# f32 front and f32 queries in an attention and expert kernel, with more filler matmuls ahead of the experts

**Profile.** How to read it: one execution, slowest core, us unless ns; L and a number is a source line. 1 busy time by engine, 2 the same in 40 slices (tenths; PEclk the granted TensorE clock), 3 DMA queues, 4 the chain that set the end, 5 groups by cost and what they waited for, 6 DMA issues and landing times.

```text
span 299.2 us, 4472 instructions; the slowest of 8 cores (295.7 to 299.2 us)
## 1 busy us (share of the span) xinstructions
PE 283.1 (95%) x1467; PEld 231.8 (77%) x1467; DVE 195.9 (65%) x435; ACT 194.2 (65%) x392; POOL 203.6 (68%) x214
## 2 busy tenths in 40 slices
PE   6699899989999998999999999999999999978996
PEld 4476587758888886788888878887888788658995
DVE  3687875784578657875686578668657417347563
ACT  3695696548666855785677568756866797634552
POOL 3388396437787754978777877776888979713553
PEclk9999999999999999999999999999999999999887
DMA  7701710000000000300000000000000000000000
GB/s 167 243 2 43 231 70 2 0 0 0 2 0 0 3 1 0 97 37 0 2 1 0 0 3 0 0 3 0 0 2 0 0 3 0 1 0 0 3 2 18
DMA packets 2405, 7.02 MB, mean 23 GB/s; under 512 B 525, under 2 KB 1230, under 8 KB 2254
## 3 DMA queue, kind: packets, MB, share of 16 engines
q1 hardware_dynamic: 1806, 6.53, 7.4%
q10 hardware_dynamic: 576, 0.20, 0.3%
HBM read 6.60 MB, written 0.13 MB: 22 GB/s over the span
## 4 chain that ended last, share of the span: by engine, by line
PE 82%; DVE 6%; ACT 3%; DMA 3%; issue 3%; POOL 2%; ACTq 0%; DVEq 0%; POOLq 0%
PE score L1047 10%; PE score L1049 10%; PE score L1048 10%; PE o_ps L1047 9%; PE o_ps L1049 9%; PE o_ps L1048 9%; PE misc L1118 7%; DMA early<-in_wq_t 3%; PE misc L1181 2%; PE misc L1180 2%; PE o_ps L1069 2%; DVE part_max L797 1%; PE misc L1078 1%; PE misc L1047 1%; PE misc L1104 1%
## 5 line engine op out<-in xcount | busy, mean ns | idle before, releaser
L495 POOL TENSOR_TENSOR p_lo<-p,p_hi 128x512 fp32r<-128x512 f32 (+1 forms) x116 | 150.6, 1302 | 56.9 <-ACT p_hi L574 47.4
L573 ACT ACTIVATE p<-score 128x512 f32<-128x512 f32 (+1 forms) x120 | 72.3, 602 | 68.3 <-PE score L1049 68.0
L797 DVE TENSOR_REDUCE part_max<-misc 128x1 f32<-128x464 f32 (+1 forms) x128 | 76.4, 636 | 29.6 <-PE misc L1118 27.3
L574 ACT ACTIVATE p_hi<-score 128x512 fp32r<-128x512 f32 (+1 forms) x120 | 71.7, 598 | 0.0
L1047 PE MATMUL o_ps<-p_hi,keys_split 128*128 128x512 f32 (+1 forms) x120 | 49.0, 408 | 0.4 <-POOL p_lo L495 0.3
L1047 PE MATMUL score<-g_hi,keys_split 128*128 128x512 f32 (+1 forms) x120 | 47.8, 398 | 1.1 <-DVE g_hi L808 1.0
L1049 PE MATMUL score<-g_lo,keys_split 128*128 128x512 f32 (+1 forms) x120 | 47.4, 395 | 0.0
L1049 PE MATMUL o_ps<-p_lo,keys_split 128*128 128x512 f32 (+1 forms) x120 | 47.4, 395 | 0.0
L1048 PE MATMUL o_ps<-p_hi,keys_split 128*128 128x512 f32 (+1 forms) x120 | 47.2, 393 | 0.0
L1048 PE MATMUL score<-g_hi,keys_split 128*128 128x512 f32 (+1 forms) x120 | 47.2, 393 | 0.0
L1118 PE MATMUL misc<-keys_split,g_hi 128*128 128x464 f32 x96 | 34.2, 408 | 1.2 <-DVE projections L764 1.0
(11 more groups left out here) (231 smaller groups left out, 477.0 us busy)
## 6 DMA issues: line engine op xcount, KB each, us to landing
early<-in_units SPq DMA_DIRECT2D x2, 960.0 KB, 5.6
early<-in_units SPq DMA_DIRECT2D x1, 1536.0 KB, 7.5
early<-in_ctx SPq DMA_DIRECT2D x2, 384.0 KB, 5.7
early<-in_wv SPq DMA_DIRECT2D x1, 512.0 KB, 7.3
early<-in_wo_t SPq DMA_DIRECT2D x1, 512.0 KB, 9.3
early<-in_wk_t SPq DMA_DIRECT2D x1, 448.0 KB, 10.0
early<-in_wq_t SPq DMA_DIRECT2D x1, 448.0 KB, 10.5
x_in<-in_x SPq DMA_DIRECT2D x1, 128.0 KB, 2.2
```

Source lines behind the costliest of these rows:

```text
L495: nc.gpsimd.tensor_tensor(p_lo[0:k, n % RP, :], p32[0:k, n % R32, :], p_hi[0:k, n % RP, :].bitcast(F32), ALU.subtract).then_inc(lows_done, 1)
L573: nc.scalar.activation(p32[0:k, n % R32, :], score[0:k, n % SBANKS, :], ACT.Exp)
L574: nc.scalar.activation(p_hi[0:k, n % RP, :], score[0:k, n % SBANKS, :], ACT.Exp).then_inc(exps_done, 1)
L797: nc.vector.tensor_reduce(part_max[:, j // 4, j % 4:j % 4 + 1], misc[:, i, 0:width], AX.X, ALU.max).then_inc(emptied[i], 1)
```

**Old kernel.**

- time, median of 3: 299.72 us (298.72 to 299.96)
- the profiled execution's own time: 300.99 us
- its span on the slowest core (3): 299.2 us
- spans of the 8 cores: 295.7 to 299.2 us
- TensorE busy: 283.1 us (95%)
- GpSimd busy: 203.6 us (68%)
- VectorE busy: 195.9 us (65%)
- ScalarE busy: 194.2 us (65%)
- TensorE in the chain that ended last: 82%
- mean granted clock, core 0 and core 3: 0.999 and 0.985

**Task.**

```python
lat = layer_norm(x_normed, ln2) * (1 + cond) + cond       # 256 tokens x 128, one batch item per core
kv_in = concat(layer_norm(ctx_1024, ln1), lat)            # 1601 + 256 = 1857 rows x 128
q = lat @ Wq.T                                            # 16 heads of 64
k, v = split(kv_in @ Wkv.T)                               # 16 heads of 64 each
out = softmax(q @ k.T / sqrt(64)) @ v @ Wo.T
x = x + out
# then a routed feed-forward block on layer_norm(x)
logits = x_n @ router_w.T                                 # 16 experts, the two best, sigmoid gates
moe = sum over chosen e of gate_e * (silu(x_n @ gate_e) * (x_n @ up_e)) @ down_e
shared = (silu(x_n @ shared_gate.T) * (x_n @ shared_up.T)) @ shared_down.T
x = x + moe + shared
```

**Patch.** The latents, the queries and the folded key weights stay f32 and are no longer split, in all pairs. The weighing of a pair is four f32 matmuls, the two heads on partitions 0 to 63 and 64 to 127 and into two banks. The first key weights, the first query weights and the norm vectors come in one transfer from one input, `head`. Norms of context rows move in part from VectorE to GpSimd, the folds change engines, the first half of the value products moves ahead of the maxima and the others alternate between the heads, the partial maxima go by column chunk and not by part, so that half of them can go ahead of the later rows, and four of them have a filler matmul. The splits of three groups of rows move into the first pair, the transfer of the late expert weights moves to pair 5. The fillers of the front go from 31 to 17, and those ahead of the last norm from 9 to 15.

```diff
-MAXW = COLS // 4 // 2 * 2
-MAXR = -(-(SC - 3 * MAXW) // 2) * 2
+EARLY_COLS = 1024
+LATE_MAX = -(-(COLS - EARLY_COLS) // 4) * 2
+MAX_COLS = [(0, EARLY_COLS // 2), (EARLY_COLS // 2, EARLY_COLS), (EARLY_COLS, EARLY_COLS + LATE_MAX), (COLS - LATE_MAX, COLS)]
...
-WARM = (9, 4, 2)
+WARM = (15, 4, 2)
...
-DVE_ROWS = [range(LATS + 3, LATS + FULL // 2), range(LATS + FULL // 2, KT - 4)]
+DVE_ROWS = range(LATS + 3, LATS + 4)
+POOL_ROWS = [range(LATS + 4, LATS + FULL // 2), range(LATS + FULL // 2, KT - 4)]
...
-BUSY = (10, 8, 6, 7)
+BUSY = (9, 2, 4, 2)
+TURN_LATE_AT = 7
+VALUE_PRODUCTS_AFTER = {4: range(0, 2), 5: range(2, 4)}
+VALUE_HALVES = range(8, 14)
+PADDED = range(1, 5)
+ROWS_LOW = {1: 2, 2: 7, 3: 9}
+ROWS_HIGH = {2: 4, 3: 5}
...
-        at[4] += [("g", 1, 0), ("g", 1, 1)]
+        at[3] += [("g", 1, 0), ("g", 1, 1)]
...
-            k = 5 + 6 * j // 16 if p == 0 else [0, 0, 1, 1, 2, 2, 3, 4, 5, 5, 6, 6, 7, 7, 8, 8][j]
+            k = 4 + 6 * j // 16 if p == 0 else [0, 0, 1, 1, 2, 2, 3, 4, 5, 5, 6, 6, 7, 7, 8, 8][j]
...
-FIRST = [("lat",), ("wk", 0, 0), ("wk", 1, 0), ("q", 0), ("g", 0, 0), ("g", 0, 1)]
+FIRST = [("wk", 0, 0), ("lat",), ("q", 0), ("wk", 1, 0), ("g", 0, 0), ("g", 0, 1)]
...
+        q = sb("q", [P, SX])
+        context_keys = sb("context_keys", [P, PAIRS, P])
+        wk = (context_keys, wk_t.rearrange("p (t d) -> p t d", d=D))
...
-            sp.dma_start(wv[:, :, :], a["wv"]).then_inc(value_in, 16)
-            sp.dma_start(wo_t[:, :, :], a["wo_t"]).then_inc(value_in, 16)
+            for g in range(2):
+                part = slice(PAIRS // 2 * g, PAIRS // 2 * (g + 1))
+                sp.dma_start(wv[:, part, :], a["wv"][:, part, :]).then_inc(value_in[g], 16)
+                sp.dma_start(wo_t[:, part, :], a["wo_t"][:, part, :]).then_inc(value_in[g], 16)
...
-            sp.wait_ge(value_copied, VALUE_PARTS)
-            sp.wait_ge(wq_split, 1)
...
+            i, n = TURNS.turn(("q", PAIRS - 1))
+            sp.wait_ge(value_copied, VALUE_PARTS)
+            sp.wait_ge(filled[i], n)
+            sp.dma_start(late_raw[:, :, :], a["units"][:, READY:UNITS, :]).then_inc(late_in, 16)
...
+            chain(nc.gpsimd.tensor_scalar(t2k[:], ident[:], lat_w[:], None, ALU.mult))
+            chain(nc.gpsimd.tensor_scalar(t2k[0:1, 1:P], minus_one[:].to_broadcast([1, D - 1]), lat_w[0:1, :], None, ALU.mult))
+            nc.gpsimd.tensor_copy(t2k[:, 0:1], less_bias[:]).then_inc(t2k_done, 1)
+
+
+            pool.wait_ge(rows_ready, 1)
+            nc.gpsimd.tensor_copy(rows_in[:, 0:LATS, 1:D], normed2[:, :, 1:D]).then_inc(token_rows, 1)
...
+                for k in POOL_ROWS[h]:
+                    ins = nc.gpsimd.tensor_scalar(rows_in[:, k, 1:D], rows_in[:, k, 1:D], mean[:, k:k + 1], rstd[:, k:k + 1],
+                                                  ALU.subtract, ALU.mult)
+                ins.then_inc(pool_rows, 1)
...
-            pool.wait_ge(others_wq_high, 1)
-            nc.gpsimd.tensor_tensor(wq_lo[:, P:], wq_raw[:, P:], wq_hi[:, P:].bitcast(F32), ALU.subtract).then_inc(wq_split, 1)
...
+            rows_low(0)
...
+                for g in range(1, len(GROUPS)):
+                    if n == ROWS_LOW[g]:
+                        rows_low(g)
...
-            act.dma_start(vec_t[:, :], a["vec_t"]).then_inc(vec_in, 16)
-
-            act.dma_start(wk_t[:, 0:P], a["wk_t"][:, 0:P]).then_inc(first_wk_in, 16)
-            act.dma_start(wq_raw[:, 0:P], a["wq_t"][:, 0:P]).then_inc(first_wq_in, 16)
+            act.dma_start(head[:, :], a["head"]).then_inc(head_in, 16)
...
-            def keys_high(s, c):
+            def keys_out(s, c):
                 lo, hi = KEY_PAIRS[c]
                 first = 1 - s
-
-                def outs(m):
-                    m = m[:, 0:(hi - lo) * D].rearrange("p (t d) -> p t d", d=D)[:, :, first:D]
-                    return [(wk[s][h][HEAD[h], lo:hi, first:D], m[HEAD[h]]) for h in range(2)]
-                take(("wk", s, c), outs, wk_hi_done)
-
-            def queries_high(p):
-                take(("q", p), lambda m: [(q_hi[rows, SX * h:SX * h + SX], m[HEAD[h], 0:SX]) for h in range(2) for rows in HEAD], q_hi_done)
+                take(("wk", s, c), lambda m: [(wk[s][:, lo:hi, first:D], m[:, 0:(hi - lo) * D].rearrange("p (t d) -> p t d", d=D)[:, :, first:D])])
...
             def weighed_high(p):
-                for s in range(2):
-                    take(("g", p, s), lambda m: [(g_hi[p % 2][:, s, :], m)], g_hi_done)
+                for h in range(2):
+                    take(("g", p, h), lambda m: [(g_hi[p % 2][:, :, SX * h:SX * h + SX], m.rearrange("p (s n) -> p s n", s=2))], g_hi_done)
...
+
             act.wait_ge(consts_done, 1)
-            fold(t1, vec_t[:, 1:2], vec_t[:, 2:3], t1_done)
-            act.wait_ge(first_wq_in, 16)
-            nc.scalar.activation(wq_hi[:, 0:P], wq_raw[:, 0:P], ACT.Copy).then_inc(wq_high, 1)
+            keys_out(0, 0)
             i, n = TURNS.turn(("lat",))
             act.wait_ge(affine_done, 1)
             act.wait_ge(filled[i], n)
-            for dst in (lat_hi, lat_t):
-                ins = nc.scalar.activation(dst[:], misc[:, i, 0:SX], ACT.Identity, scale=q_affine[:, 0:1], bias=q_affine[:, 1:2])
-                if dst is lat_hi:
-                    ins.then_inc(lat_high, 1)
-            ins.then_inc(emptied[i], 1)
-            fold(t2k, lat_w[:], less_bias[:], t2k_done)
...
+            nc.scalar.activation(lat_t[:], misc[:, i, 0:SX], ACT.Identity, scale=q_affine[:, 0:1], bias=q_affine[:, 1:2]).then_inc(emptied[i], 1)
+            take(("q", 0), lambda m: [(q[:], m[:, 0:SX])])
+            keys_out(1, 0)
             act.wait_ge(rstd_done, 2)
             normalise(0)
-            queries_high(0)
+            weighed_high(0)
+            for j in range(2):
+                cols_high_copy(j)
...
-            for j in range(COL_CHUNKS):
-                c = columns(j)
-                nc.scalar.activation(cols_in[:, c], turned_bank(j)[:, 0:c.stop - c.start], ACT.Copy).then_inc(cols_copied, 1)
-            for j in range(2 * VALUE_PARTS):
-                value_weights_out(j)
-                if j % 2 == 1:
-
-                    lo, hi = GROUPS[j // 2]
-                    if hi == KT:
-                        hi = KT - 1
-                        nc.scalar.activation(rows_hi[0:REST, hi, :], rows_in[0:REST, hi, :], ACT.Copy)
-                    nc.scalar.activation(rows_hi[:, lo:hi, :], rows_in[:, lo:hi, :], ACT.Copy).then_inc(high_set, 1)
+            value_weights_out(2)
+            for j in range(2, COL_CHUNKS):
+                cols_high_copy(j)
+            value_weights_out(3)
+            for j in range(2, COL_CHUNKS):
+                cols_copy(j)
+            value_weights_out(4)
+            rows_high(0)
+            value_weights_out(5)
+            fold(t2, lat_w[:], lat_b[:], t2_done)
+            value_weights_out(6)
+            rows_high(1)
             for n in range(LEAD):
                 exps(n)
+            value_weights_out(7)
 
             for p in range(PAIRS):
                 at = slot_uses(p)
...
+            dve.wait_ge(head_in, 16)
+            fold(t1, vec_t[:, 1:2], vec_t[:, 2:3], t1_done)
...
-                if h == 0:
-                    nc.vector.memset(rows_in[:, lo:hi, 0:1], 1.0)
-                    i, n = TURNS.taken(("lat",))
-                    dve.wait_ge(emptied[i], n)
-                    dve.wait_ge(wq_high, 1)
-                    nc.vector.tensor_tensor(wq_lo[:, 0:P], wq_raw[:, 0:P], wq_hi[:, 0:P].bitcast(F32), ALU.subtract)
-                    nc.vector.tensor_tensor(lat_lo[:], lat_t[:], lat_hi[:].bitcast(F32), ALU.subtract).then_inc(lat_done, 1)
...
-            normalise(0)
-            keys_low(0, 0)
-            keys_low(1, 0)
-            queries_low(0)
-            dve.wait_ge(rstd_done, 3)
-            normalise(1)
-            dve.wait_ge(wq_in, 16)
-            nc.vector.tensor_copy(wq_hi[:, P:], wq_raw[:, P:]).then_inc(others_wq_high, 1)
+            normalise()
             weighed_low(0)
             for _, _, j in FIRST_MAX:
                 maximum(0, j)
...
-                            queries_high(u[1])
-                            if u[1] <= 2:
-                                queries_low(u[1])
-                        elif u[0] == "wk":
-                            keys_low(u[1], u[2])
+                            queries_out(u[1])
...
+            def value_products(g, quarters):
+
+                if quarters[0] == 0:
+                    pe.wait_ge(value_in[g], 32)
+                    if g:
+                        pe.wait_ge(value_copied, 2)
+                        pe.wait_ge(cols_copied, 2)
+                for n in quarters:
+                    for o in range(2):
+                        ins = mm(value_bank(2 * g + o)[:, n * P:n * P + P], wv[HEAD[o], 4 * g + n, :], wo_t[HEAD[o], 4 * g + n, :], start=True, stop=True)
+                        if n == 3:
+                            ins.then_inc(value_multiplied, 1)
+
```

(199 more changed lines are left out.)

98 lines of the change are left out of this document (21 added, 77 removed).

**Forecast.** TensorE was taken to bound the kernel from first score to last output. Front -7.4, pairs +0.9 - 0.8 + 0.7 and tail -1.0 summed to -7.6 us, giving 292.1 us, between 289.0 and 295.5 us.

**After the run.** The kernel now needs 2.8% less time.

The changed kernel takes 290.97 us (290.50 to 291.59, 4 runs) against 299.46 us (298.72 to 299.96, 4 runs) beside it: a ratio of 0.972, with a 95% interval of 0.969 to 0.975, or 8.5 us less. The profiled execution took 290.50 us; its spans are 288.0 to 288.7 us, where those of before are 295.7 to 299.2 us. Executions in which the cores of one die ran slower at a lower clock are left out of all comparisons. The profiled execution of before was a long one, 300.99 us or 1.5 us above this median, so the two profiles differ by 10.5 us and the medians by 8.5 us.

The account below looks back on a forecast made before the run.

Parts of the forecast that it names:

- the largest term: In the front: the first score comes near 27 us, 7.4 us sooner.
- The terms for the pairs: In the pairs: 0.9 us more for f32 queries, 0.8 us back behind the keys, 0.7 us more for row splits.
- the gain of 1 us in the tail: Ahead of the last norm: six more fillers close a gap where most cores fall to clock 0.81; 1 us less.
- the bound of the new front: In the front: VectorE's and GpSimd's statistics and norms of the context bound it, first maximum near 14 us.
- the strongest case against the forecast: Pairs and front: f32 heads do not overlap, clock falls, first score only 4 us sooner; 303.5 us; chance of slower 0.04.
- the other half: In the front: TensorE with fewer fillers falls to the lower clock, bringing the first score only 4 us forward.
- The f32 query: In the pairs: an f32 query costs about 0.1 us more than the split one, 0.9 us in all.
- 0.8 us back behind the keys: In the pairs: the shorter chain behind the keys gives back 0.8 us.
- 0.7 us lost to row splits: In GpSimd's first pair: row splits moved there cost 0.7 us.

**Why the prediction was right, and where it was not.**

The forecast was 292.1 us with a range of 289.0 to 295.5 us; measured were 290.97 us, 8.5 us less than before. The direction and the largest term were right. The terms for the pairs came out the other way (1.2 us less instead of 0.8 us more), the gain of 1 us in the tail was not the fillers' and hardly shows in the medians, and the bound of the new front was named incompletely. That the total was only 1.1 us off is in part luck, as these misses work against each other.

**Main cause: the first score comes 7.4 us sooner.** It was forecast near 27 us, from 34.4, and came at 27.06 us (34.43 before), both on the core with the longest span. This is the cause of the gain: it is 7.4 of the 8.5 us, and the pairs give another 1.2 us. The first maximum, forecast near 14 us, came at 14.14 us, and VectorE's sixteen reductions ended at 25.4 us. The forecast had 25.5 us, but its working, 14 us and sixteen of 0.63 us, gives only 24; the difference is 0.5 us until the first one starts and some 0.9 us of waits for TensorE among the first seven. What made the first score earlier is in part measured. Turning all rows into columns before the first partial maximum, while TensorE is kept busy with fillers, costs 4.6 us (295.54 us): so the largest single part that was measured is that half of the maxima no longer waits for the second half of the rows. The single transfer of the early weights is worth 2.3 us (293.29 us with three transfers), and 2.1 to 2.6 us on the old kernel (297.34 us with that alone, against 299.46 and 299.93 us). What the missing splits give by themselves was not isolated, and the parts need not add up. With all rows first, the changed kernel has its first maximum at 18.4 to 19.9 us, no sooner than the old kernel with one transfer (16.6 to 17.7 us). GpSimd's norms, 0.8 us a row, are not what held it: ScalarE's norms of the later rows ended after them on every core, behind copies that the new order puts ahead of them. With ScalarE's program in its old order the price of turning all rows first may be less than 4.6 us; no run tried that.

**The bound of the new front was named incompletely.** The forecast said that VectorE's and GpSimd's statistics and norms of the context bound it. If that were all, later weights should hide behind them in part, at a cost expected near 0.6 us; with three transfers in place of one they cost 2.3 us. ScalarE takes keys, latents and queries ahead of its norms in program order, and on the slowest core these norms were pushed from 10.9 to 13.1 us, in part because the granted clock fell to 0.62 to 0.72 behind TensorE's longer wait. Both chains are close to bounding.

**The two heads' f32 products overlap, as expected; the size was off.** With both heads on one half of the array, a pair takes 28.98 us against 28.11 us and the kernel 297.87 us, 6.9 us more, of which 5.8 us lie in the pairs. That the heads do not overlap was half of the strongest case against the forecast, and it is excluded; the other half, a lower clock in the front with fewer fillers, did not come either (1.00 throughout on the slowest core). The Trainium skill, in "TensorE: Matmul & The Clock Gate", section "Part 3: Packing small matmuls — row/col tiling", states that matmuls on different row groups of the array run at the same time; the 0.87 us a pair agree. But even overlapped, the weighing costs about 0.35 us more than the eight fp32r matmuls, where nothing was counted; some 0.2 us of that are gaps, as matmuls start 0.1 us late where the half-depth products begin and where they end. The f32 query, counted at 0.1 us, costs 0.08 us. A steady pair grew by 0.42 us, some 2.9 us over seven pairs, where 0.9 us was forecast.

**The pairs still got shorter by 1.2 us, where 0.8 us more was forecast.** The forecast had 0.9 us for the queries, 0.8 us back behind the keys and 0.7 us lost to row splits on GpSimd in the first pair. Instead four waits for VectorE, 2.8 us in all, went away: 1.5 us of them in the first pair, where VectorE no longer spends eight operations on query splits between the maxima. The change also starts the maxima of that pair one tile of keys earlier, and no run tells the two apart. The row splits cost no wait that the trace shows (0.3 us for GpSimd before and after). With the growth of 0.4 us a pair, the first and third pair gained 4.0 us in all. Idle time is counted only from the modelled end of the matmul before; counted from start to start, the four matmuls came 1.63, 0.67, 1.33 and 0.54 us behind the one ahead of them, where 0.11 to 0.24 us is usual, which is 3.4 us. About 0.6 us stay unassigned.

**The tail: the fillers did nothing, and the medians hardly hold a gain there.** The forecast counted 1 us for six more fillers ahead of the last norm. With nine in place of fifteen the changed kernel takes 291.26 us and keeps its clock (0.999 to 1.000). The tail takes 35.5 us where the granted clock stays at 1.00, 2.4 GHz, before or after, and took 37.4 us on a core at 0.81, a level between the two of 1.2 and 2.4 GHz. Those 1.9 us are in the two profiles, which differ by 10.5 us. The medians differ by 8.5 us, which the front (7.4) and the pairs (1.2) already fill, and in most other executions of the kernel before no core's mean clock is low enough for such a tail (0.991 or more in 15 of 17, against 0.979 to 0.986 on six cores of the profiled one). Why some executions fall to 0.81 there stays open. The Trainium skill, in "TensorE: Matmul & The Clock Gate", section "Seeing it yourself", describes a limiter that takes a whole die to 13/16, 81%, when several of its cores run dense matmuls; the level agrees with the 0.81 here, but the drop was not the whole die's: cores 0 and 1 kept 1.00 until 290 us while cores 2 and 3 of their die ran at 0.81.

**What to carry to other kernels.**

When a stage waits for all of its input and works through it in pieces, order the pieces so that the first need only the first half of the input; here going back on that cost 4.6 us. An f32 product in place of a split one takes work off the engines that feed TensorE: two waits for VectorE in the first pair, 1.5 us, were gone with the query splits, though the maxima there were also started earlier. Half-depth f32 products are cheap when two of them sit on different halves of the array (here into different banks), but count the gaps around them. Before crediting fillers with a clock, take them out again, and before pricing a low clock, see whether more than one execution shows it.

**What the runs showed of the hardware.**

- Changing the program order of four half-depth products did not change their starts or the time (291.45 us): the timeline has both heads' first products ahead of either's second, 0.53 us apart in both kernels. With all four on one half of the array the first four matmuls took 0.96 us instead of 0.54.
- With all rows turned first, a wait of TensorE of 4.4 us in the front was followed by a granted clock of 0.50 to 0.53, the level of 1.2 GHz, from 16 to 22 us; the kernel lost 2.3 us by it, and 20 fillers in the wait kept the clock at 1.00.
- The first weight loads land at different times on the eight cores. In the kernel before, two loads of 64 KB took 4.2 to 8.3 us from issue to landing; the one transfer of 130.5 KB in their place took 2.9 to 3.7 us in the changed kernel. With three transfers the first score spread over 2.9 us between cores (26.1 to 29.0), with one over 0.8 us in the changed kernel and up to 1.9 us in its variants.
